# Eighteen barrier-separated passes of a graph and product-key kernel become one unrolled stream

## The chip, the cores and the metric

The kernel runs on one core of one Trainium2 chip. Its engines are TensorE (PE), VectorE (DVE), ScalarE (ACT), GpSimd (POOL) and SyncE (SP), each with its own instruction queue; they wait for each other on semaphores. The metric is the device time of one execution in microseconds (us), lower is better. The kernel before takes 10988.02 us, median of 3 runs (10987.12 to 10988.55).

## The reference, cut to what matters

The input is 64 graphs of 128 nodes with 128 features (`x`) and an adjacency matrix of 128 by 128 each. Eight layers follow one another; each adds to `x` what it computes of the normalised `x`:

```python
x = x + _L0_gnn_ref(_layernorm(x, axis=-1), adj, ...)    # convolution, distances, gated update
x = x + _L0_ffn_ref(_layernorm(x, axis=-1), ...)         # 8 experts, 2 of them used
x = x + _L1_gnn_ref(_layernorm(x, axis=-1), adj, ...)    # masked attention over nodes
x = x + _L1_ffn_ref(_layernorm(x, axis=-1), ...)         # 6 experts of 3 layers
x = x + _L2_gnn_ref(_layernorm(x, axis=-1), adj, ...)    # masked attention
x = x + _L2_ffn_ref(_layernorm(x, axis=-1), ...)         # product-key memory, below
x = x + _L3_gnn_ref(_layernorm(x, axis=-1), adj, ...)    # neighbour sum, 2 layers
x = x + _L3_ffn_ref(_layernorm(x, axis=-1), ...)         # 8 experts of width 512
```

The product-key memory decides the time. For each node and each of 8 heads it finds the 16 best of 16384 keys (as pairs of 128 by 128 half keys), fetches the 16 rows of a key table and a value table, and adds them up with softmax weights; an attention among the 128 nodes of a graph uses these sums as its keys and values:

```python
k = jnp.einsum('bnhk,bnhkd->bnhd', kv_scores, keys_table[ind])
v = jnp.einsum('bnhk,bnhkd->bnhd', kv_scores, values_table[ind])
sim = jnp.einsum('bihd,bjhd->bhij', q, k)
...
```

Per graph that is 128 nodes x 8 heads x 16 rows, each of 1 KB (key and value side by side).

## The kernel before

A tile is one graph: 128 nodes in the 128 partitions. Four tiles make a group, handled side by side as 128 by 512 data; there are 16 groups. `one_pass` runs up to three groups at different depths: the current one (`front`: l0gnn, l0ffn, l1gnn, l1ffn, l2gnn, search), the one before it (`gather`: the fetches and the four attentions) and the one before that (`tail`: the last tile's attention, l3gnn, l3route, l3experts, store). Passes 0 and 1 are written out, passes 2 to 15 are a hardware loop (`nc.Fori(2, GROUPS)`), passes 16 and 17 are written out again. Every pass is a Block and ends in an all-engine barrier that sets all semaphores back to zero, so that every pass waits on the same values.

A tile needs 128 fetches ("gathers"), one per head and rank: `gather_pool` (L1115 and after) issues them from POOL, each bringing 128 rows of 1 KB into one of `RING = 24` slots of `ring`. For each, `sum_dve` (L1130 and after) has DVE multiply the slot by its weight and add it to the accumulator `kv` (L1141 for the first of a head, L1144 for the others). POOL may be at most 24 gathers ahead of the finished sums (`sums_done`). `kv` has two halves, so tile t may be summed only when attention t-2 has read its half.

DVE's program interleaves these sums with the stages: a call `fill(n)` stands wherever a stage has a wait, and raises a count of sums due by `n * PACE`; the sums due are then written there. Before an attention, all sums of its tile are forced. The indices come from `search_dve` (the best 16 half keys) and `lookup_dve` (the best 16 pairs of a tile; L1069 writes its indices): tiles 0 and 1 of a group are looked up at the end of the group's own pass ("early", with the l3 experts of the oldest group between the steps), tiles 2 and 3 in the next pass inside l0ffn and l1ffn ("late").

The order within a full pass is: last attention of the oldest group, l0gnn, l0ffn with a late lookup, l1gnn, attention 0, l1ffn with a late lookup, l2gnn, l3gnn, attention 1, search, attention 2, l3route, early with l3experts. SP loads `x` and the adjacency at the start of a pass (L1380, L1381), and at its end stores the oldest group (L1386) and waits for that (L1387). After the last sum DVE and ACT copy `x_mid` to `x_old`, `x_cur` to `x_mid` and so on (L1471, L1473), then comes the barrier. All matrix products go through a helper (L348), transposes of the normalised x through L344.

Of the kernel before, what the change touches and what calls it, by code (L numbers as in the profile page):

```python
# [16 lines left out]
GROUPS = B // GRAPHS  # L32
# [11 lines left out]
PACE = 0.8  # L44
# [39 lines left out]
class Steps:  # L84

    def __init__(self, sem, names):
        self.sem = sem
        self.value = {n: k + 1 for k, n in enumerate(names)}
        self.count = len(names)  # L90

    def at(self, name, turn=0):

        return self.value[name] + turn * self.count

def build(nc, x_d, adj_d, table_d, wbig_d, cols_d, rows_d, b2_d, out_d):
# [3 lines left out]
    with ExitStack() as ctx:  # L101
# [40 lines left out]
        x_cur = sb("x_cur", [P, T])  # L142
        x_mid = sb("x_mid", [P, T])
        x_old = sb("x_old", [P, T])
        adj_row = sb("adj_row", [P, T])
        adjT = sb("adjT", [P, T])
        adjT_mid = sb("adjT_mid", [P, T])
        adjT_old = sb("adjT_old", [P, T])
        xn = sb("xn", [P, T])
        xnT = sb("xnT", [P, T])  # L150
        xnT_mid = sb("xnT_mid", [P, T])
# [5 lines left out]
        bn_st = sb("bn_st", [P, GRAPHS, 6])  # L157
        bn_mv = sb("bn_mv", [P, GRAPHS, 2])
        std = sb("std", [P, GRAPHS])
        rstd = sb("rstd", [P, GRAPHS])  # L160
        tmps = sb("tmps", [P, 7 * T])
        tmp = [tmps[:, k * T:(k + 1) * T] for k in range(7)]
        h1pad = sb("h1pad", [P, GRAPHS, P + 2 * PAD])

        sml = [sb(f"sml{k}", [P, GRAPHS, 8]) for k in range(5)]
        idx8 = sb("idx8", [P, GRAPHS, 8], U32)
        col4 = [sb(f"col4{k}", [P, GRAPHS]) for k in range(4)]
        expert_wT = sb("expert_wT", [8, T])

        coord, coord_sq, sq_row, coord_m2 = tmp[5][0:3, :], tmp[4][0:3, :], tmp[6][0:1, :], expert_wT[0:3, :]  # L170
# [8 lines left out]
        cand = tmp[4][:, 0:HEADS * CAND].rearrange("p (h c) -> p h c", h=HEADS)  # L179
        fscore, pos, posf, fidx = (tmp[6][:, k * PER_TILE:(k + 1) * PER_TILE].rearrange("p (h k) -> p h k", h=HEADS)  # L180
# [14 lines left out]
        xq_last = sb("xq_last", [P, P])  # L195

        ps = [ctx.enter_context(nc.psum_tensor(f"ps{k}", [P, 512], F32))[:] for k in range(8)]

        code = ps[5][:, 0:HEADS * CAND].rearrange("p (h c) -> p h c", h=HEADS)
# [4 lines left out]
        x_in = sem("x_in")  # L204
# [6 lines left out]

        def steps(stage, pe, act, dve):
            return tuple(Steps(sem(f"{stage}_{e}"), n) for e, n in (("pe", pe), ("act", act), ("dve", dve)))

        LN_P, LN_A, LN_D = ["xnT"], ["std", "xnT"], ["var", "xn"]
        G0 = steps("l0gnn", ["adjT", *LN_P, "h1", "s", "sq", "conv", "dist", "msg", "nmp", "gh", "r", "z", "gi", "o"],
                   ["adjT", *LN_A, "h1", "s", "s2", "sq", "xconv", "exp", "msg", "nmp", "r", "z", "n"],
                   [*LN_D, "conv", "A", "pre_n", "o", "x"])

# [50 lines left out]
        def x_of(e, experts):  # L270
# [3 lines left out]
        F0 = moe_steps("l0ffn", ["gate"], [], [], 8, 2, 2)  # L274
        F1 = moe_steps("l1ffn", ["rh", "gate"], ["rh", "exp", "exp2"], ["max", "gap"], 6, 1, 3)
        F3 = moe_steps("l3ffn", ["gate", "xn2T"], ["exp", "std2", "xn2T"], ["max", "var2", "xn2"], 8, 4, 2)
        G1 = steps("l1gnn", [*LN_P, "hT", "h", "hA", "e", "hp"], [*LN_A, "hT", "h", "hA", "exp", "hp", "coeff"],
                   [*LN_D, "e", "att", "logit", "x"])
        G2 = steps("l2gnn", [*LN_P, "v", "q", "k", "s", "pT", "oT", "y"], [*LN_A, "v", "q", "k", "exp", "pT", "oT"],
                   [*LN_D, "s", "p", "x"])  # L280
        blk = range(8)
        PK = steps("search", [*LN_P, *[n for b in blk for n in (("q", b), ("sim", b, 0), ("sim", b, 1))]],
                   [*LN_A, *[n for b in blk for n in (("q", b), ("sim", b))]],
                   [*LN_D, *[("top", b) for b in blk], "num"])

        EARLY = steps("early", [], ["w"], [(n, g) for g in (0, 1) for n in ("gap", "idx")])
        LATE = steps("late", [], [("w", 2), ("w", 3)], [(n, g) for g in (2, 3) for n in ("gap", "idx")])
        AT = steps("attend", ["q0", "q1", "k0", "k1", "s0", "s1", "pT0", "pT1", "o0", "o1", "y"],
                   ["q0", "q1", "k0", "k1", "e0", "e1", "pT0", "pT1", "o0", "o1"],
                   ["s0", "s1", "p0", "p1", "x"])  # L290
        G3 = steps("l3gnn", [*LN_P, "agg", "h0", "h1", "y"], [*LN_A, "h0", "h1"], [*LN_D, "h", "x"])

        def v4(ap):
            return ap.rearrange("p (g d) -> p g d", g=GRAPHS)
# [4 lines left out]
        class Chain:  # L299
# [13 lines left out]
        def ln_dve(dve, ch, S, x, out, fill):  # L313
            Pe, A, D = S
            for g in range(GRAPHS):
                ins = nc.vector.bn_stats(bn_st[:, g, :], tok(x, g))  # L316
            ch.link(ins)
            for g in range(GRAPHS):
                ins = nc.vector.bn_aggr(bn_mv[:, g, :], bn_st[:, g, :])  # L319
# [1227 lines left out]
```

## Time and profile before

| what | value |
|---|---|
| median of 3 runs | 10988.02 us |
| the profiled execution | 10973.91 us, its span 10972.1 us |
| granted TensorE clock, mean | 0.663 |
| POOL busy | 7903.6 us (72% of the span), 8192 gathers |
| DVE busy | 7654.5 us (70%) |
| PE busy | 4988.6 us (45%) |
| ACT busy | 2358.4 us (21%) |
| HBM | 100 GB/s over the span |

The page's busy share is an average: POOL is not busy in pass 0 (no gathers yet) and in pass 17 (none left). Its idle time consists of a short step between two gathers, of the stretch at either end, and of the ends of passes. An instruction row of the timeline gives start, duration and, in brackets, the idle time of the engine before it with what ended it.

### The profile page before, as it was taken

The page shows a single profiled execution, that of the slowest core. Times are in us where ns is not written, and L with a number is a line of the kernel's source. Part 1 is how long each engine was busy: PE and PEld are TensorE (multiplying, and loading weights), DVE is VectorE, ACT ScalarE, POOL GpSimd, SP SyncE. Part 2 cuts the span into 40 slices and gives each one's busy share as a digit, 9 for nine tenths or more (in the row PEclk, how much of TensorE's full clock was granted, in tenths as well). Part 3 has the DMA queues.
Part 4 walks back from the last instruction along what each step waited for, and adds up shares of the span by engine and source line. Part 5 has one row for each costly group of instructions (what it writes and reads, how often), then busy time and mean ns, then how long its engine had stood idle before and what let it go on. Part 6 is the DMA issues. An engine that isn't in the chain of part 4 may idle for free. (4 is left out here: it accounts for less than half of the span.)

```text
span 10972.1 us, 94667 instructions
## 1 busy us (share of the span) xinstructions
PE 4988.6 (45%) x21440; PEld 3377.2 (31%) x21440; DVE 7654.5 (70%) x28283; ACT 2358.4 (21%) x4413; POOL 7903.6 (72%) x8205
## 2 busy tenths in 40 slices
PE   6432545354454535445364454535445364454205
PEld 3221333242333323323232333323323233333104
DVE  4775686777768676686777768676686777768634
ACT  2211222122222212222122222212222122222102
POOL 0577777777777777777777777777777777777774
PEclk7655667576666667666576666667666576666657
DMA  1233333333333333333333333333333333333332
GB/s 47 80 103 105 103 105 103 104 104 104 104 104 104 104 104 104 104 105 103 104 104 104 104 104 104 104 104 104 104 104 103 104 104 104 103 103 104 104 105 62
DMA packets 419804, 1106.17 MB, mean 101 GB/s; under 512 B 131897, under 2 KB 156609, under 8 KB 418754
## 3 DMA queue, kind: packets, MB, share of 16 engines
q0 software_dynamic: 393216, 1074.27, 34.1%
q1 hardware_dynamic: 25922, 24.91, 0.7%
q14 instruction: 478, 3.92, 0.1%
q8 instruction: 188, 3.08, 0.1%
HBM read 1094.46 MB, written 4.19 MB: 100 GB/s over the span
## 5 line engine op out<-in xcount | busy, mean ns | idle before, releaser
L1123 POOL DMA_INDIRECT ring<-in_table_dram,idx_cur x8192 | 7901.7, 965 | 2950.5 <-issue 2465.8
L1144 DVE SCALAR_TENSOR_TENSOR kv<-ring,wgt_cur,kv 128x256 f32<-128x256 f32 x7680 | 3476.3, 481 | 2316.5 <-DMA ring<-in_table_dram,idx_cur 2275.3
L348 PE MATMUL ps<-wbig,tmps 128*128 128x128 f32 (+1 forms) x8832 | 1267.2, 326 | 998.9 <-ACT tmps L968 761.7
L348 PEld LDWEIGHTS ps<-wbig,tmps 128*128 128x128 f32 (+1 forms) x8832 | 1205.7, 236 | 1602.1 <-ACT tmps L968 944.1
L348 PE MATMUL ps<-xnT,wbig 128*128 128x512 f32 (+2 forms) x1248 | 928.3, 842 | 55.6 <-ACT xnT L338 43.2
L344 PE MATMUL ps<-ident,xn 128*128 128x128 f32 x512 | 142.5, 433 | 1237.4 <-DVE xn L325 1237.4
L528 ACT ACTIVATE tmps<-ps,cols 128x512 f32<-128x512 f32 x608 | 417.8, 687 | 1099.2 <-PE ps L348 1099.2
L348 PE MATMUL ps<-xnT_mid,wbig 128*128 128x128 f32 x768 | 176.5, 423 | 874.4 <-DVE place L1012 592.5
L1141 DVE TENSOR_SCALAR kv<-ring,wgt_cur 128x256 f32<-128x256 f32 x512 | 180.3, 357 | 446.7 <-DMA ring<-in_table_dram,idx_cur 432.2
L344 PEld LDWEIGHTS ps<-ident,xn 128*128 128x128 f32 x512 | 91.3, 216 | 1268.7 <-DVE xn L325 1264.6
L348 PEld LDWEIGHTS ps<-xnT_mid,wbig 128*128 128x128 f32 x768 | 165.1, 326 | 885.7 <-issue 873.1
L973 ACT COPY simb<-ps 128x512 f32<-128x512 f32 x256 | 137.4, 589 | 1164.8 <-DVE place L1012 1102.0
L348 PE MATMUL ps<-xq_last,wbig 128*128 128x128 f32 x256 | 59.9, 428 | 688.3 <-issue 457.4
L348 PE MATMUL ps<-at_k,wbig 128*128 128x512 f32 x512 | 301.9, 675 | 121.9 <-DVE at_k L550 121.9
L348 PE MATMUL ps<-at_q,wbig 128*128 128x512 f32 x512 | 309.9, 698 | 63.0 <-DVE at_q L550 63.0
L1199 ACT ACTIVATE at_q<-ps 128x512 f32<-128x512 f32 x64 | 38.2, 597 | 1382.4 <-PE ps L348 1382.4
L348 PE MATMUL ps<-tmps 128*128 128x128 f32 x1280 | 230.9, 341 | 226.5 <-DVE tmps L840 176.1
L1063 DVE TENSOR_TENSOR simb<-ps,tmps 128x1600 f32<-128x1600 f32 (+1 forms) x192 | 327.7, 1707 | 2.3
L1066 DVE TENSOR_REDUCE tmps<-simb 128x32 f32<-128x1600 f32 (+1 forms) x192 | 326.6, 1701 | 0.2
L348 PEld LDWEIGHTS ps<-xnT,wbig 128*128 128x128 f32 (+2 forms) x1248 | 255.3, 248 | 227.3 <-issue 108.3
L348 PE MATMUL ps<-tmps,wbig 128*128 128x512 f32 x480 | 300.7, 738 | 14.6 <-DVE tmps L1274 14.6
L539 DVE SCALAR_TENSOR_TENSOR x_cur<-ps,sml,x_cur 128x128 f32<-128x128 f32 x896 | 251.7, 344 | 59.2 <-PE ps L348 47.9
(252 smaller groups left out, 9085.6 us busy)
## 6 DMA issues: line engine op xcount, KB each, us to landing
ring<-in_table_dram,idx_cur POOLq DMA_INDIRECT x8192, 2.8
wbig<-in_wbig_dram SPq DMA_DIRECT2D x1, 10027.0 KB, 29.7
x_cur<-in_x_dram SPq DMA_DIRECT2D x16, 256.0 KB, 4.1
adj_row<-in_adj_dram SPq DMA_DIRECT2D x16, 256.0 KB, 5.1
out_dram<-x_old SPq DMA_DIRECT2D x16, 256.0 KB, 3.1
wbig<-in_wbig_dram SPq DMA_DIRECT2D x1, 1793.5 KB
cols<-in_cols_dram SPq DMA_DIRECT2D x1, 202.5 KB
rows<-in_rows_dram SPq DMA_DIRECT2D x1, 2.6 KB
```

Of the source, the lines that this page charges most:

```text
L344: ins = nc.tensor.transpose(tok(ps[0], g), tok(xn, g), ident)
L348: return nc.tensor.matmul(out, lhsT, rhs, start=start, stop=stop, skip_group_check=True)
L528: nc.scalar.activation(hidden[n % 3], ps[n % 2], ACT.Gelu, bias=C(bias, n)).then_inc(A.sem, 1)
L539: ins = nc.vector.scalar_tensor_tensor(tok(x, g), tok(ps[2 + e % 2], g), sml[4][:, g, e:e + 1], tok(x, g), ALU.mult, ALU.add)
L973: ins = nc.scalar.copy(simb[:, b % 2, 4 * hh:4 * hh + 4, :], v4(ps[2 + hh]))
L1063: ch.link(nc.vector.tensor_tensor(look, code[:, hs, 0:n].unsqueeze(2).to_broadcast(shape), posf[:, hs, ks].unsqueeze(3).to_broadcast(shape ...
L1066: ch.link(nc.vector.tensor_reduce(fidx[:, hs, ks], look, AXX, ALU.min, apply_absolute_value=True))
L1123: pool.indirect_dma_start(ring[:, n % RING, :], None, table_d, bass.IndirectOffsetOnAxis(idx_cur[:, c:c + 1], 0))\
L1141: nc.vector.tensor_scalar(acc, ring[:, n % RING, :], w, None, ALU.mult).then_inc(sums_done, 1)
L1144: nc.vector.scalar_tensor_tensor(acc, ring[:, n % RING, :], w, acc, ALU.mult, ALU.add)\
L1199: nc.scalar.mul(at_buf[f][0], ps[at_bank[f][0]], float(P) ** -0.5).then_inc(A.sem, 1)
```

## The change

- The passes become one stream: `order` lists the steps of 18 passes, and each engine's program is written out from end to end in one Block. The hardware loop, the barriers between passes and the reset of semaphores go; every semaphore counts on (`Steps` gets a `base`), and every wait has its own value.
- `x`, the transposed adjacency and the query data no longer move between buffers: `x_bufs` and `adjT_bufs` have three rotating buffers, `xq_bufs` two. The copies of L1471, L1473 and ACT's three go. A group's buffer is that of the group three before it.
- SP's order is: x of pass p, a wait for l2gnn's use of the adjacency of the group before, adjacency of pass p, then (from p = 2) a wait for the l3 experts of group p-2, its store, and a wait for the store.
- Lookups, weights and attentions have a signal per tile (`lookup[t]`, `attend[t]`). POOL waits for the indices of each tile by itself, and its 8192 gathers are one list. Weights of the two early tiles are made separately.
- The last attention of the oldest group moves from ahead of l0gnn to behind it.
- `PACE` goes from 0.8 to 0.88, and `fill` caps what is due: at most the tiles that are looked up, and at most `AHEAD = 8` sums past the tile of the next attention. What the cap takes is not due later.

```diff
-PACE = 0.8
+PACE = 0.88
+AHEAD = 8
...
+        x_bufs = [sb(f"x{k}", [P, T]) for k in range(3)]
...
+        def x_of_group(gr):
+            return x_bufs[gr.number % 3][:, 0:gr.size * P]
...
         def gather_pool(pool):
-            for n in range(GRAPHS * PER_TILE):
+            for n in range(B * PER_TILE):
                 t, k, h = n // PER_TILE, n % PER_TILE // HEADS, n % HEADS
-                if n % PER_TILE == 0 and t >= 2:
-                    pool.wait_ge(LATE[2].sem, LATE[2].at(("idx", t)))
+                if n % PER_TILE == 0:
+                    pool.wait_ge(lookup[t][2].sem, lookup[t][2].at("idx"))
                 if n >= RING:
                     pool.wait_ge(sums_done, n - RING + 1)
...
-            pool.wait_ge(sums_done, GRAPHS * PER_TILE)
-            pool.dma_reset(range(ring_full[0].num, ring_full[-1].num + 1))
...
-        one_pass(0, True, False, False)
-        one_pass(1, True, True, False)
-        with nc.Fori(2, GROUPS) as i:
-            one_pass(i, True, True, True)
-        one_pass(GROUPS, False, True, True)
-        one_pass(GROUPS + 1, False, False, True)
...
+        def pass_of(p):
...
+            out += [("l0gnn", cur)] if cur else []
+            out += [("attend", old.tiles[-1])] if old else []
+            out += [("l0ffn", cur, late[0] if late else None)] if cur else [("late", t) for t in late]
+            out += [("l1gnn", cur)] if cur else []
+            out += turn(0)
+            out += [("l1ffn", cur, late[1] if late[1:] else None), ("l2gnn", cur)] if cur else []
+            out += [("l3gnn", old)] if old else []
+            out += turn(1)
+            out += [("search", cur)] if cur else []
+            out += turn(2)
+            out += [("l3route", old)] if old else []
+            out += [("early", cur, old)] if cur else [("l3experts", old)]
+            return out
+
+        order = [step for p in range(PASSES) for step in pass_of(p)]
...
+            @block.sync
+            def _(sp):
+                for p in range(PASSES):
+                    if p < len(groups):
+                        gr = groups[p]
+                        here = slice(gr.first, gr.first + gr.size)
+                        sp.dma_start(v4(x_of_group(gr)), x_d[here].rearrange("g n d -> n g d"))\
+                            .then_inc(x_in[p % 3], 16)
+                        if p >= 1:
+                            last, name = END_OF[p - 1]["adj"]
+                            sp.wait_ge(last.sem, last.at(name))
+                        sp.dma_start(v4(adj_row_buf[:, 0:gr.size * P]), adj_d[here].rearrange("g n m -> n g m"))\
+                            .then_inc(adj_in, 16)
...
+                    if p >= 2:
+                        gr = groups[p - 2]
+                        here = slice(gr.first, gr.first + gr.size)
+                        last, name = END_OF[p - 2]["l3experts"]
+                        sp.wait_ge(last.sem, last.at(name))
+                        sp.dma_start(out_d[here].rearrange("g n d -> n g d"), v4(x_of_group(gr))).then_inc(x_out, 16)
+                        sp.wait_ge(x_out, 16 * (p - 1))
...
+                def sums(upto):
+
+                    while done[0] < min(looked[0] * PER_TILE, (attended[0] + 2) * PER_TILE, upto):
+                        sum_dve(dve, done[0])
+                        done[0] += 1
+
+                def fill(n):
+
+                    ahead = (attended[0] + 1) * PER_TILE + AHEAD
+                    due[0] = max(min(due[0] + n * PACE, looked[0] * PER_TILE, ahead), done[0])
+                    sums(int(due[0]))
+
+                for step in order:
+                    kind, what = step[:2]
+                    if kind == "attend":
+                        sums((what + 1) * PER_TILE)
+                        attend_dve(dve, ch, what, fill)
+                        attended[0] += 1
...
+        nc.all_engine_barrier()
```

## Rows read from the trace of the kernel before

**Rows 1.** The page's part 1: busy us, share of the span, instructions.

```profile
span 10972.1 us, 94667 instructions
PE 4988.6 (45%) x21440; PEld 3377.2 (31%) x21440; DVE 7654.5 (70%) x28283; ACT 2358.4 (21%) x4413; POOL 7903.6 (72%) x8205
```

**Rows 2.** Groups by line, POOL: operation, count, busy us, mean ns, idle before.

```profile
L1123 POOL DMA_INDIRECT ring<-in_table_dram,idx_cur x8192 | 7901.7, 965 | 2950.5 <-issue 2465.8 <-DVE kv L1144 479.5 <-DVE kv L1141 5.2
```

**Rows 3.** Waits of DVE: us in total, times, longest us.

```profile
DVE kv L1144 <- DMA ring<-in_table_dram,idx_cur: 2275.3, 3062, 3.0
```

**Rows 4.** Busy time by stretch: passes 1, 7 and 16, gathers alone.

```profile
341.00:990.00 649.00, 219.34 (x876) 143.91 (x876) 448.43 (x1644) 103.99 (x203) 493.03 (x512) 0.60 0.36 105
4289.00:4939.00 650.00, 311.83 (x1340) 210.99 (x1340) 475.02 (x1763) 147.80 (x276) 494.16 (x512) 0.67 0.36 104
10210.00:10855.00 645.00, 132.58 (x704) 106.75 (x704) 317.25 (x846) 67.30 (x148) 488.79 (x512) 0.59 0.37 105
```

**Rows 5.** Timeline of POOL: first gathers after three ends of passes.

```profile
994.90 0.95 POOL L1123 DMA_INDIRECT ring<-in_table_dram,idx_cur  x1 [4.88 <-issue]
...
4947.27 0.94 POOL L1123 DMA_INDIRECT ring<-in_table_dram,idx_cur  x1 [8.42 <-issue]
...
10210.43 0.94 POOL L1123 DMA_INDIRECT ring<-in_table_dram,idx_cur  x1 [4.93 <-issue]
```

**Rows 6.** Timeline of DVE and POOL: end of pass 0, first gather.

```profile
317.20 0.29 DVE L1069 TENSOR_TENSOR idx_cur<-tmps,head_base 128x128 uint32<-128x128 f32 x1
...
341.29 1.10 POOL L1123 DMA_INDIRECT ring<-in_table_dram,idx_cur  x1 [338.55 <-issue]
```

**Rows 7.** Timeline, POOL, DVE and PE: last gather, last sum, last attention.

```profile
10853.94 0.95 POOL L1123 DMA_INDIRECT ring<-in_table_dram,idx_cur  x1 [0.30 <-issue]
...
10856.66 0.48 DVE L1144 SCALAR_TENSOR_TENSOR kv<-ring,wgt_cur,kv 128x256 f32<-128x256 f32 x1 [0.66 <-DMA ring<-in_table_dram,idx_cur]
...
10858.77 3.67 PE L348 MATMUL ps<-xq_last,wbig 128*128 128x128 f32 x16 [57.85 <-PEq L1474]
10862.27 1.04 PE L1169 MATMUL ps<-ident,kv 128*128 128x128 f32 x8
...
10864.80 0.69 DVE L1224 TENSOR_TENSOR at_s<-ps,causal 128x512 f32<-128x512 f32 x1 [7.32 <-PE ps L348]
...
10876.03 0.87 DVE L316 BATCH_NORM_STATS2 bn_st<-x_old 128x6 f32<-128x128 f32 x4
```

**Rows 8.** Groups of DVE in 5490.3 to 5576.0: the sums during early.

```profile
L1144 DVE SCALAR_TENSOR_TENSOR kv<-ring,wgt_cur,kv 128x256 f32<-128x256 f32 x67 | 28.9, 481 | 5.0 <-DMA ring<-in_table_dram,idx_cur 4.4
```

**Rows 9.** Timeline of DVE and SP: end of early in pass 7, store.

```profile
5574.41 0.48 DVE L1144 SCALAR_TENSOR_TENSOR kv<-ring,wgt_cur,kv 128x256 f32<-128x256 f32 x1 [0.41 <-DMA ring<-in_table_dram,idx_cur]
5574.82 1.12 DVE L539 SCALAR_TENSOR_TENSOR x_old<-ps,sml,x_old 128x128 f32<-128x128 f32 x4
...
5576.10 0.40 SPq L1386 DMA_DIRECT2D out_dram<-x_old  x1
```

**Rows 10.** The page's part 6: DMA issues, KB each, median us to landing.

```profile
x_cur<-in_x_dram SPq DMA_DIRECT2D x16, 256.0 KB, 4.1
...
out_dram<-x_old SPq DMA_DIRECT2D x16, 256.0 KB, 3.1
```

**Rows 11.** Timeline of DVE: l0gnn of pass 0, its first instruction, the next stage's.

```profile
14.58 0.87 DVE L316 BATCH_NORM_STATS2 bn_st<-x_cur 128x6 f32<-128x128 f32 x4 [4.04 <-DMA x_cur<-in_x_dram]
...
66.54 0.87 DVE L316 BATCH_NORM_STATS2 bn_st<-x_cur 128x6 f32<-128x128 f32 x4
```

**Rows 12.** The same two of pass 7, where sums stand between.

```profile
4974.62 0.87 DVE L316 BATCH_NORM_STATS2 bn_st<-x_cur 128x6 f32<-128x128 f32 x4
...
5038.90 0.87 DVE L316 BATCH_NORM_STATS2 bn_st<-x_cur 128x6 f32<-128x128 f32 x4
```

**Rows 13.** Groups of DVE in 5038.9 to 5100.6: the sums during l0ffn.

```profile
L1144 DVE SCALAR_TENSOR_TENSOR kv<-ring,wgt_cur,kv 128x256 f32<-128x256 f32 x43 | 19.0, 481 | 6.9 <-DMA ring<-in_table_dram,idx_cur 6.5
```

**Rows 14.** Groups of DVE in 5316.7 to 5452.5: the sums during search.

```profile
L1144 DVE SCALAR_TENSOR_TENSOR kv<-ring,wgt_cur,kv 128x256 f32<-128x256 f32 x99 | 43.3, 476 | 9.9 <-DMA ring<-in_table_dram,idx_cur 9.8
```

More of the change, by code:

```diff
@@ L84, with __init__, at @@
 class Steps:
-    def __init__(self, sem, names):
+    def __init__(self, sem, names, base):
         self.sem = sem
[L89 to L94, printed above, removed]
+        self.value = {n: base + k + 1 for k, n in enumerate(names)}
+    def at(self, name):
+        return self.value[name]
+class Group:
+    def __init__(self, number, first, size):
+        self.number, self.first, self.size = number, first, size
+        self.tiles = range(first, first + size)
 def build(nc, x_d, adj_d, table_d, wbig_d, cols_d, rows_d, b2_d, out_d):
@@ L272, in x_of, with adjT_of_group, xq_of_group @@
             return ("x", e) if e < experts - 1 else "x"
[L274 to L291, printed above, removed]
+        lookup = [steps("lookup", [], ["w"], ["gap", "idx"]) for _ in range(B)]
+        attend = [steps("attend", ["q0", "q1", "k0", "k1", "s0", "s1", "pT0", "pT1", "o0", "o1", "y"],
+                        ["q0", "q1", "k0", "k1", "e0", "e1", "pT0", "pT1", "o0", "o1"],
+                        ["s0", "s1", "p0", "p1", "x"]) for _ in range(B)]
+        groups = [Group(n, sum(SIZES[:n]), size) for n, size in enumerate(SIZES)]
+        def x_of_group(gr):
+            return x_bufs[gr.number % 3][:, 0:gr.size * P]
+        def adjT_of_group(gr):
+            return adjT_bufs[gr.number % 3][:, 0:gr.size * P]
+        def xq_of_group(gr):
+            return xq_bufs[gr.number % 2][:, 0:gr.size * P]
         def v4(ap):
-            return ap.rearrange("p (g d) -> p g d", g=GRAPHS)
+            return ap.rearrange("p (g d) -> p g d", d=P)
         def tok(ap, g):
@@ L1026, in sums_of_pairs, with lookup_dve @@
             return ins
-        def lookup_dve(dve, ch, fill, g, S, between=lambda s: None):
-            Pe, A, D = S
+        def lookup_dve(dve, ch, fill, t, between=lambda s: None):
+            Pe, A, D = lookup[t]
+            g = t - group_of(t).first
             sums_of_pairs(cand, CAND_RECTS, score[:, g, 0], score[:, g, 1])
@@ new lines, in build, with end_of @@
+        order = [step for p in range(PASSES) for step in pass_of(p)]
+        def end_of(step):
+            kind, what = step[:2]
+            if kind == "attend":
+                return [(attend[what][2], "x")]
+            if kind == "late":
+                return [(lookup[what][2], "idx")]
+            if kind == "early":
+                out = [(lookup[what.tiles[:2][-1]][2], "idx")]
+                return out + ([END_OF[step[2].number]["l3experts"]] if step[2] else [])
+            if kind == "l3route":
+                return []
+            return [END_OF[what.number][kind]]
```

1730 lines of the change are left out of this document (864 added, 866 removed).

## Prediction

> **What bounds the kernel now.** I read the page's shares first: POOL is busy 72% of the span and DVE 70% [rows 1], so by the average neither binds. The group of POOL's one hot line says more: 8192 gathers of 965 ns each, and 2950.5 us of idle time before them [rows 2]. To see where that idle time lies I took a pass by itself: 512 gathers take 650 us in pass 7, 649 in pass 1 and 645 in pass 16 [rows 4], which is 1.27 us per gather (650 / 512), although DVE is busy 475 us of that stretch in pass 7 and only 317 us in pass 16. A gather takes 0.95 us and is followed by an idle step of 0.30 us that waits for nothing [rows 7]; the rest is somewhat longer gathers. DVE on its side waited 3062 times for a gathered row to land, never over 3.0 us [rows 3]. So inside a pass POOL's stream of gathers ends last, and the sums follow it. POOL's only longer gaps are the 15 ends of passes: 4.88 us at the first, 4.93 at the last, and 13 between of which the row at 4947.27 stands for all (8.4 to 8.7 us) [rows 5]. The span is then 341.3 us until the first gather [rows 6], 8192 x 1.269 = 10397 us of gathers, the 15 gaps, and 117.2 us from the end of the last gather (10854.9) to the end [rows 7].
>
> **What goes.** Each end of a pass costs its gap less the normal 0.30 us step: 13 x (8.55 - 0.30) + 2 x 4.6 = 116.5 us. I take 117. What hid nothing there (copies, store, reset, barrier) no longer stands between two gathers: POOL's wait per tile is on indices that early writes while POOL still fetches the tile before, a tile being 128 x 1.27 = 162.5 us.
>
> The gap is 8.4 us where the hardware loop jumps back and 4.9 us where the pass is written out [rows 5]. The Trainium skill (Runtime: NRT & Kernel Launch, Instruction fetch mechanics) says that a taken branch breaks the sequential prefetch of instructions, while straight code streams in nearly for free. By that rule alone only the 13 jumps go, 13 x 3.5 = 46 us; the rows give the whole gap, because the remaining 4.9 us stand where nothing jumps. By the rule alone the sum below would be 71 us higher, 10991 us; since the rows speak against it, it has no chance of its own beyond a part of that of no change. A price of the longer program is not to be seen either: the written-out pass 1 has the pace of pass 7 [rows 4].
>
> **Front and tail.** Today gather 0 starts at 341.29, though the indices of tile 0 are written by 317.20 + 0.29 [rows 6]; with a signal per tile it starts there: 24 us gained. The ring holds 24 gathers = 30 us, and DVE's first sums come after the second lookup (20 us) and its weights (about 2 us), so the ring does not fill. At the end, the last attention today runs from its query products at 10858.77 to DVE's next stage at 10876.03; with those products done beforehand it runs from the key transposes (10862.27) on, which start at the last sum (10857.14) [rows 7]. That is 10876.03 - 10862.27 = 13.8 us instead of 18.9, 5 us gained. The copies cost DVE 0.85 us a pass, which hides beside gathers.
>
> **What is added: a place where POOL runs into its ring.** Here the new order and the cap meet. I counted the sums that each `fill` of a full pass places under `PACE` 0.88 and the cap: l0gnn 37, last attention 0, l0ffn 47, l1gnn 35, attention 0 46 (38 of them forced), l1ffn 52, l2gnn 41, l3gnn 18, attention 1 17, search 109, attention 2 19 (11 forced), l3route 17, early 74; together 512. Forced sums make DVE wait for POOL, so each pass is in step with POOL at attentions 0, 1 and 2. Of the three tiles that lie between, two have room. Search places 107 sums in 135.8 us today and loses 9.9 us of it to waits for gathers [rows 14], and has 162.5 us less some 18 for the attention. The stages between attentions 0 and 1 get 8 + 111 sums from their fills, the last 9 are forced, and today the same stages run without a gap of POOL's. The third stretch runs from attention 2 over l3route, early and l0gnn of the next group to the last attention, which now stands behind l0gnn. There the cap binds: 8 + 17 + 74 + 37 = 136 sums, eight past the tile, and none during the attention that follows. POOL may issue 136 + 24 = 160 gathers; number 161 waits for sum 137, which comes only in the l0ffn that follows. How late that is:
>
> Early does not fall behind. In 85.7 us it holds 67 sums of 28.9 us and 5.0 us of waits [rows 8], so 51.8 us of its own; with 74 sums at 0.43 us (28.9 / 67) it is 84 us, against 94 us (74 x 1.27) in which POOL fetches for them. So the last sum of early, number 99 of its tile, waits for its gather. From the end of gather 99:
> - sum 99 ends 2.3 us later (last gather and last sum: 10854.89 to 10857.14 [rows 7]);
> - the last expert's x follows 1.1 us after the sum, and the store is issued 0.2 us after that [rows 9];
> - the store takes 3.1 us to land and the load of x, now queued on SP behind it because the group three on uses the same buffer, 4.1 us [rows 10]; with 0.1 between, 7.3. DVE waits at l0gnn's first instruction (nothing is filled ahead of it), and all that is queued behind it waits too, sums included;
> - l0gnn without a sum takes 66.54 - 14.58 = 52.0 us [rows 11], and 64.3 us with 51 sums paced by POOL [rows 12]. Its waits on PE cover the new sums except some 1.5 us of those in the layer norm and after the convolution: 53.5;
> - the attention: 17.3 us (10858.77 to 10876.03) [rows 7] and 0.2 for the signal;
> - statistics of the next layer norm 1.3 us, and sum 137, 0.5.
>
> Together 83.7 us. POOL has 61 gathers (100 to 160) and a step for that, 61 x 1.27 + 0.3 = 77.8 us. So POOL stands still for about 6 us where it stood 8.4 before. Bounds: the attention lies between 13.8 us and the 18.9 from the last sum on [rows 7]; l0gnn between 52.0 and 58, which is 64.3 less the 14 sums that it no longer has, at 0.43 [rows 8, 11, 12]. That puts the stall between 1 (6 - 3.5 - 1.5) and 12 us (6 + 1.6 + 4.5); x, whose loads all run today in the gap without gathers, may land later than 4.1 us, which is a rival below. I take 6, from the nearest rows. It cannot turn into a gain below zero.
>
> L0ffn then runs with a full ring. It has 61.7 us with 43 sums and 6.9 us of waits today [rows 13], so 54.8 + 4 x 0.43 = 56.5 us for 47 sums, against 59.7 us in which POOL fetches 47: DVE frees slots as fast as POOL takes them, and no further stall follows. In l1gnn and at the forced sums it catches up.
>
> The stall needs an early with experts ahead of an l0gnn. That is so between passes 2 and 15: 13 times. In pass 1's early there are no experts and the x load waits for nothing; behind pass 15 there is no l0gnn. 13 x 6 = 78 us come back.
>
> **The sum.** 10973.9 - 117 - 24 - 5 + 78 = 10905.9 for the profiled execution, span 10904. The median of the runs stood 14.1 us above that execution, which I add: 10920 us, 0.6% below 10988.
>
> **Rivals.** *The stall stays out*: l0gnn and the attention are some 6 us shorter than the rows of pass 0 and of the tail say, or SP is faster. Then 10988 - 117 - 24 - 5 = 10842. For it speaks that half a dozen us in 84 decide; against it, that pass 0's l0gnn has neither sums nor gathers beside it, so that its 52.0 us are its own waits on PE and ACT.
>
> *Slower*: the load of x behind the store. Today no load of `x` runs beside gathers; if store and load, sharing the DMA engines with them (0.36 busy [rows 4]), take 15 us together instead of 7.3, the stall is 13.7 us, 178 us in all, and the time 10842 + 178 = 11020, 0.3% slower. Every us on that chain costs 13 us. It becomes slower than before from a stall of 11.2 us (146 / 13), slower by over 0.2% from 13. For it: nothing covers this wait. Against it: the store already runs beside gathers today and takes 3.1 us.
>
> *It does not do what it says*: the unrolled stream leaves the pace of gathers or adds a fetch cost of its own. At 1% on 1.27 us that is 104 us and eats the gain; passes 1 and 16 speak against it.
>
> **How the numbers follow.** What a measurement of this kernel can tell from no change is about 0.2%, 22 us. A stall of 3 to 9.5 us (10881 to 10966), the forecast: 0.42, faster. Under 3 us (10842 to 10881): 0.18, faster. 9.5 to 13 us, or a smaller stall with another loss (10966 to 11010): 0.20, same. Above, by the load of x (0.13) or by pace (0.07): 0.20, slower. The range 10842 to 11020 takes the bounds of the stall and leaves out some 2 in 10, mostly above.
>
> **What would show it.** POOL has no gap of 4 us at tile ends, and gather 0 starts near 317. If I am right, 13 gaps of 3 to 10 us stand 32 gathers into every fourth tile, ended by a DVE sum (L1144's or L1141's like), with the first sum of l0ffn as releaser; DVE shows 13 waits of 4 to 7 us for x. No gap there would mean the first rival; gaps over 13 us, with long waits for x, the second; a pace above 1.28 us between gaps, the third. Stalls at other attentions or at tile starts (indices late) would make the prediction wrong in a way that I have not priced.

## The result, and the profile after

| | before | after |
|---|---|---|
| time, median of 5 runs | 10988.02 us (10982.54 to 10994.08) | 11050.12 us (11039.18 to 11059.39) |
| ratio, 95% interval | | 1.0057 [1.0042, 1.0072] |
| span of the profiled execution | 10972.1 us | 11048.1 us |

The forecast was 10920 us, faster; the kernel became 62 us slower, above the range. The difference of the two spans is +75.9 us, and it can be split without a rest. The page's part 1 and the groups of the gathers and the sums, after:

```profile
span 11048.1 us, 94102 instructions
PE 5088.6 (46%) x21440; PEld 3471.6 (31%) x21440; DVE 7569.4 (69%) x28299; ACT 2351.5 (21%) x4379; POOL 8035.2 (73%) x8205
...
L1183 POOL DMA_INDIRECT ring<-in_table_dram,idx_cur x8192 | 8033.3, 981 | 2900.7 <-issue 1964.0
L1200 DVE SCALAR_TENSOR_TENSOR kv<-ring,wgt_cur,kv 128x256 f32<-128x256 f32 x7680 | 3387.1, 480 | 1801.9 <-DMA ring<-in_table_dram,idx_cur 1759.5
```

Against [rows 2], POOL's idle time before gathers fell by 49.8 us (2950.5 to 2900.7): what the change was made of, and what the prediction worked out, is nearly all in this column (it counts the wait ahead of the first gather too). But the same 8192 gathers were busy 131.6 us longer (7901.7 to 8033.3; 965 to 981 ns each), which no step of the prediction held. The tail gave 5.9 us (span less the end of the last gather: 117.2 before, 11048.1 - 10936.7 = 111.4 after), but one execution shows little here: the tails of the other traces below run from 110 to 120 us. -49.8 + 131.6 - 5.9 = 75.9.

The idle column first. POOL's timeline, at the first gather and early in tile 28 (start and length, and in brackets the idle time before it and its releaser):

```profile
319.61 1.13 POOL L1183 DMA_INDIRECT ring<-in_table_dram,idx_cur  x1 [316.88 <-DVE idx_cur L381]
...
5003.09 1.17 POOL L1183 DMA_INDIRECT ring<-in_table_dram,idx_cur  x1 [0.30 <-issue]
5011.61 0.94 POOL L1183 DMA_INDIRECT ring<-in_table_dram,idx_cur  x1 [7.34 <-DVE kv L1200]
```

Gather 0 starts 21.7 us earlier than in [rows 6], and the gaps at the ends of passes of [rows 5] are gone. In their place stand 13 gaps of 5.7 to 8.9 us, all at the 33rd gather of tiles 8, 12, ... 56 and all released by a sum, and three of 0.6 to 1.0 us; above the normal 0.30 us these 16 hold 88.7 us, where the 15 of before held 116.7. The chain that leads to the gap at 5011.61, from POOL's, DVE's and SyncE's timelines (the first row is gather 99 of tile 27), and DVE's two waits that belong to it (us in total, times, longest):

```profile
4925.34 0.95 POOL L1183 DMA_INDIRECT ring<-in_table_dram,idx_cur  x1 [0.30 <-issue]
...
4928.14 0.49 DVE L1200 SCALAR_TENSOR_TENSOR kv<-ring,wgt_cur,kv 128x256 f32<-128x256 f32 x1 [0.81 <-DMA ring<-in_table_dram,idx_cur]
4928.55 1.12 DVE L657 SCALAR_TENSOR_TENSOR x<-ps,sml,x 128x128 f32<-128x128 f32 x4
4929.69 0.38 SPq L1424 DMA_DIRECT2D out_dram<-x  x1
...
4932.76 0.37 SPq L1410 DMA_DIRECT2D x<-in_x_dram  x1
...
4936.09 0.87 DVE L443 BATCH_NORM_STATS2 bn_st<-x 128x6 f32<-128x128 f32 x4 [4.54 <-DMA x<-in_x_dram]
...
4990.56 0.69 DVE L577 TENSOR_TENSOR x<-x,ps 128x512 f32<-128x512 f32 x1 [1.09 <-PE ps L519]
4997.88 0.69 DVE L1280 TENSOR_TENSOR at_s<-ps,causal 128x512 f32<-128x512 f32 x1 [6.63 <-PE ps L305]
...
5009.68 0.87 DVE L443 BATCH_NORM_STATS2 bn_st<-x 128x6 f32<-128x128 f32 x4
5010.59 0.38 DVE L446 BATCH_NORM_AGGREGATE bn_mv<-bn_st 128x2 f32<-128x6 f32 x4
5010.89 1.24 DVE L1200 SCALAR_TENSOR_TENSOR kv<-ring,wgt_cur,kv 128x256 f32<-128x256 f32 x3
```

```profile
DVE kv L1200 <- DMA ring<-in_table_dram,idx_cur: 1759.5, 2388, 2.7
...
DVE bn_st L443 <- DMA x<-in_x_dram: 61.9, 14, 4.7
```

This is the forecast chain, link by link: last sum of early, last expert, store, load of x, l0gnn, attention, statistics, sum 137. Of the 14 waits of up to 4.7 us for x, 13 are those that the prediction named, and one is the first load's, as before [rows 11]; the waits for gathers became fewer than in [rows 3].

Now the busy column. A gather takes 0.946 us in the median in both kernels, but the slowest 5% begin at 1.10 us before and at 1.17 us after, and some are far above. The longest of the group of tiles 28 to 31 is the gather of 3.26 us here, with DVE beside it (in l1gnn; DVE's line is one unbroken row of 16 sums):

```profile
5072.17 0.95 POOL L1183 DMA_INDIRECT ring<-in_table_dram,idx_cur  x1 [0.30 <-issue]
5072.24 6.42 DVE L1200 SCALAR_TENSOR_TENSOR kv<-ring,wgt_cur,kv 128x256 f32<-128x256 f32 x16
5073.42 0.95 POOL L1183 DMA_INDIRECT ring<-in_table_dram,idx_cur  x1 [0.30 <-DVE kv L1200]
5074.67 1.25 POOL L1183 DMA_INDIRECT ring<-in_table_dram,idx_cur  x1 [0.30 <-DVE kv L1200]
5076.22 3.26 POOL L1183 DMA_INDIRECT ring<-in_table_dram,idx_cur  x1 [0.30 <-DVE kv L1200]
5079.79 0.95 POOL L1183 DMA_INDIRECT ring<-in_table_dram,idx_cur  x1 [0.30 <-issue]
```

DVE had 16 rows waiting in the ring and added them up without a pause, 5072.24 to 5078.66. The gather that started at 5076.22 ended at 5079.48, 0.8 us after the last of these sums. The three gathers ahead of it stood beside the same row and took 0.95, 0.95 and 1.25 us: the stop does not begin with the row, and what decides which gather is held is not shown. A gather of 2.5 to 4.1 us stands at the 82nd to 84th place of the first tile in all of groups 2 to 14. Over the whole trace a gather beside one sum alone takes 0.946 us in the mean, beside four sums and nothing else it is 131 ns longer (314 gathers), beside seven 2313 ns (10 gathers), beside ten 3499 ns (one).

### The profile page after: what moved, and what is told of

It is laid out like the page before. It is cut to its first block, busy times and chain, and to the rows that moved or that the text cites. A ratio compares the mean times of both kernels' runs of the same rounds, so it can differ in the third digit from the quotient of the medians.

```text
span 11048.1 us, 94102 instructions
## 1 busy us (share of the span) xinstructions
PE 5088.6 (46%) x21440; PEld 3471.6 (31%) x21440; DVE 7569.4 (69%) x28299; ACT 2351.5 (21%) x4379; POOL 8035.2 (73%) x8205
## 4 chain that ended last, share of the span: by engine, by line
DVE 27%; POOL 22%; PE 19%; issue 11%; DMA 10%; ACT 3%; DVEq 0%; SPq 0%; POOLq 0%
POOL ring L1183 22%; PE ps L305 16%; DMA ring<-in_table_dram,idx_cur 9%; DVE kv L1200 8%; DVE x L657 2%; DVE tmps L1107 1%; DVE tmps L378 1%; DVE place L1118 1%; DVE score L1104 1%; PE ps L1223 1%; DVE place L1115 1%; ACT tmps L1262 1%; PE ps L471 1%; DVE xn L452 1%; DVE simb L375 1%
## 5 line engine op out<-in xcount | busy, mean ns | idle before, releaser
L1183 POOL DMA_INDIRECT ring<-in_table_dram,idx_cur x8192 | 8033.3, 981 | 2900.7 <-issue 1964.0
L1200 DVE SCALAR_TENSOR_TENSOR kv<-ring,wgt_cur,kv 128x256 f32<-128x256 f32 x7680 | 3387.1, 480 | 1801.9 <-DMA ring<-in_table_dram,idx_cur 1759.5
L305 PE MATMUL ps<-xq,wbig 128*128 128x128 f32 (+1 forms) x1280 | 474.5, 545 | 983.6 <-DVE place L1118 653.0
L305 PE MATMUL ps<-xnT,wbig 128*128 128x512 f32 (+2 forms) x992 | 677.7, 781 | 44.9 <-ACT xnT L465 32.4
L1223 PE MATMUL ps<-ident,kv 128*128 128x128 f32 x512 | 124.3, 424 | 1237.8 <-DVE kv L1200 1237.8
L305 PEld LDWEIGHTS ps<-xq,wbig 128*128 128x128 f32 x1280 | 278.0, 317 | 1028.3 <-DVE place L1118 657.4
L1223 PEld LDWEIGHTS ps<-ident,kv 128*128 128x128 f32 x512 | 102.5, 224 | 1251.4 <-DVE kv L1200 1251.4
L657 DVE SCALAR_TENSOR_TENSOR x<-ps,sml,x 128x128 f32<-128x128 f32 x1408 | 395.2, 343 | 136.8 <-PE ps L305 124.8
L305 PEld LDWEIGHTS ps<-tmps 128*128 128x128 f32 x1280 | 242.3, 284 | 219.1 <-DVE tmps L958 115.3
L1256 ACT COPY at_k<-ps 128x512 f32<-128x512 f32 x64 | 37.5, 586 | 1267.0 <-PE ps L1223 1267.0
```

The source lines that it names most:

```text
L305: return nc.tensor.matmul(out, lhsT, rhs, start=start, stop=stop, skip_group_check=True)
L657: ins = nc.vector.scalar_tensor_tensor(tok(x, g), tok(ps[2 + e % 2], g), sml[4][:, g, e:e + 1], tok(x, g), ALU.mult, ALU.add)
L1183: pool.indirect_dma_start(ring[:, n % RING, :], None, table_d, bass.IndirectOffsetOnAxis(lookup_slot(idx_cur, t)[:, c:c + 1], 0))\
L1200: nc.vector.scalar_tensor_tensor(acc, ring[:, n % RING, :], w, acc, ALU.mult, ALU.add)\
L1223: ins = nc.tensor.transpose(chunk(banks[at_bank[f][1]], j), kv[:, t % 2, 4 * f + j, 0:P], ident)
```

## The experiments

Two theories for the 131.6 us. *Bursts*: while DVE runs sums without a pause, POOL cannot work on its gather; the cap and the wait of the last attention leave DVE with a full ring more often, and it clears it in bursts. *Long program*: the unrolled stream makes each gather dearer. Every kernel was compared with the kernel before in the same batch, and medians of the kernel before moved between 10981 and 10991 us; so ratios are given. The columns of gathers are those of the POOL group of each trace (as in [rows 2]), each of one profiled execution; that of kernel 4 took 11105 us, the longest of its four.

| kernel | time, us | ratio to before | gathers busy | idle before gathers |
|---|---|---|---|---|
| before | 10988 | 1 | 7901.7 | 2950.5 |
| the change | 11050 | 1.0057 [1.0042, 1.0072] | 8033.3 | 2900.7 |
| 1: pace 0.80, no cap | 10866 | 0.9891 [0.9874, 0.9907] | 7936.4 | 2813.1 |
| 2: pace 0.80, cap 8 | 10976 | 0.9994 [0.9985, 1.0004] | 8040.1 | 2816.4 |
| 3: attention ahead of l0gnn | 11001 | 1.0018 [1.0009, 1.0028] | 8000.3 | 2879.0 |
| 4: store twice | 11078 | 1.0087 [1.0070, 1.0103] | 8041.2 | 2938.7 |
| 5: change, memset behind every third sum | 10960 | 0.9973 [0.9962, 0.9983] | 7934.9 | 2905.9 |
| 6: no cap, the same | 10824 | 0.9849 [0.9832, 0.9865] | 7896.6 | 2810.6 |
| 7: before, the same | 10957 | 0.9969 [0.9959, 0.9980] | 7880.5 | 2953.8 |
| 8: change, memset behind every sum | 10929 | 0.9944 [0.9927, 0.9960] | 7902.2 | 2909.0 |
| 9: no cap, memset behind every sum | 10817 | 0.9845 [0.9828, 0.9861] | 7883.1 | 2814.3 |
| 10: pace 0.88, no cap | 10977 | 0.9990 [0.9980, 1.0000] | 8014.1 | 2837.8 |

**A gather beside one kind of DVE work.** The program holds nothing but gathers and DVE's operations:

```
two_sbuf: scalar_tensor_tensor(kv, src, w, kv)       one_psum: scalar_tensor_tensor(kv, bank, w, kv)
to_psum:  scalar_tensor_tensor(bank, src, w, kv)     one_sbuf: tensor_scalar(kv, src, w)
all_psum: tensor_scalar(bank, bank, w)               256 gathers beside 900 or 1000 of one kind, or none
```

> Leaves the computation out: nine phases of 256 gathers of 128 rows from the same table, issued as in the kernel, each phase beside one kind of back-to-back work on DVE: none; a sum with two SBUF inputs into SBUF; the same with one input in PSUM; with two SBUF inputs into PSUM; a scaling SBUF to SBUF with one input; a scaling PSUM to PSUM; sums and PSUM scalings in turn; three sums and one PSUM scaling in turn; none. Theory 'bursts' by a resource that POOL and DVE share: the gather takes about 0.95 us beside none and beside PSUM to PSUM, and a multiple of it (2 us or more, as far as the changed kernel's gathers over a row of 7 to 10 sums show) beside sums with two SBUF inputs; with one short operation in between it comes back to under 1.2 us. Rival 'the gather only looks long because the ring is full or the descriptors wait': 0.95 us in all phases.

Busy time by stretch, one stretch for each of the first seven phases: none, two_sbuf, one_psum, to_psum, one_sbuf, all_psum, and two_sbuf with all_psum in turn (window, its length, then DVE's and POOL's busy us with the number of instructions; the last three columns are not used here). Below them one gather of the second phase:

```profile
1.60:321.50 319.90, 5.35 (x10) 242.15 (x256) 1.00 0.37 108
324.60:995.10 670.50, 356.07 (x900) 592.85 (x256) 1.00 0.17 50
998.10:1317.70 319.60, 319.60 (x817) 241.94 (x256) 1.00 0.36 105
1350.80:2021.40 670.60, 356.12 (x900) 592.91 (x256) 1.00 0.17 50
2024.50:2344.20 319.70, 312.28 (x1000) 241.99 (x256) 1.00 0.36 105
2347.40:2667.00 319.60, 319.60 (x817) 241.94 (x256) 1.00 0.36 105
2700.20:3092.30 392.10, 354.21 (x900) 314.42 (x256) 1.00 0.29 85
...
330.29 351.20 POOL L153 DMA_INDIRECT ring<-in_table_dram,idx  x1 [0.30 <-issue]
```

Alone, 256 gathers are busy 242 us. Beside back-to-back sums with two SBUF inputs the first four gathers went through, and the fifth stood for 351.20 us, until all 900 sums were through; it made no difference whether these wrote to SBUF or to PSUM. With one input in PSUM, with a single input from SBUF, or with PSUM alone, DVE could be just as busy (319.60 of 319.60 us) and the gathers took their 242 us. With a PSUM scaling in every second place they took 314 us. I had expected a multiple of 0.95 us, not a full stop. The rival by which a gather only looks long falls: nothing but the number of SBUF inputs differs between the second and the third row.

The Trainium skill (SBUF — State Buffer, Who interferes with whom) states such a rule: a VectorE instruction with two SBUF inputs takes the second one through a read interface that it shares with GpSimd instructions that read SBUF, and this is locked and not divided. These rows agree that it is a lock. The page gives it for the length of one instruction; here one gather was held over 886 instructions in a row.

**What lets a gather in.** The same with small operations between the sums, or with waits.

```
+ every 2nd (4th) place: memset(tiny[:, n % 8])          # one column, SBUF
+ every 2nd (4th) place: tensor_scalar(bank[:, 256:257], bank[:, 257:258], w)
+ every sum (every 4th) waits for the end of the one before
+ tensor_tensor of 128 columns, two SBUF inputs;  max of 128 columns
```

> Leaves the computation out: nine phases of 256 gathers, as in the first measurement of this kind, each beside one kind of work on DVE: none; sums with a memset of one column in every second place; in every fourth place; sums with a scaling of one PSUM column in every second place; in every fourth; sums that each wait for the end of the one before; sums of which every fourth waits so; additions of 128 columns with two SBUF inputs, back to back; the maximum of 128 columns, back to back. If the shared resource is held by an unbroken row of instructions with two SBUF inputs and let go as soon as one without them, or a pause, stands between, then all phases but the additions run at 0.95 to 1.5 us a gather, and the additions stop POOL for their whole length (over 200 us). If it takes a pause of some length, the phases with one column leave the gathers stopped for some 300 us and only the waits let them through.

Stretches: none; memset in every second and in every fourth place; PSUM column in every second; a wait before each sum; additions of two SBUF inputs; maximum:

```profile
1.60:321.50 319.90, 5.35 (x10) 242.17 (x256) 1.00 0.36 108
324.60:644.40 319.80, 187.22 (x900) 242.12 (x256) 1.00 0.36 105
647.30:967.70 320.40, 280.71 (x900) 242.68 (x256) 1.00 0.35 105
969.90:1436.80 466.90, 234.90 (x900) 389.20 (x256) 1.00 0.24 72
1875.20:2210.30 335.10, 312.25 (x640) 257.38 (x256) 1.00 0.34 100
2584.40:3091.30 506.90, 202.40 (x1000) 429.24 (x256) 1.00 0.22 66
3094.20:3413.90 319.70, 289.87 (x1500) 242.00 (x256) 1.00 0.36 105
```

A memset of one column in every fourth place is enough: 242.7 us for 256 gathers. Its price on DVE is small: a sum with a memset behind it takes 416 ns (187.22 us for 450), a sum in an unbroken row 396 (356.07 for 900). A one-column operation on PSUM is not enough, against the expectation: one gather stood 126.7 us beside it in every second place and 103.4 us in every fourth. So an instruction without two SBUF inputs does not always end the stop, and what exactly ends it stays open. Plain additions stop POOL as the sums do (one gather stood 188.2 us); the maximum, with one input, does not.

**1 and 2: the constants.**

```diff
-PACE = 0.88
-AHEAD = 8
+PACE = 0.8
+AHEAD = 128      # first kernel; 8 in the second
```

> The changed stream with two constants: the pace of sums 0.80 as in the kernel before, and the cap AHEAD at 128, which then never binds; order, signals and buffers are the change's. Both theories: the 13 stalls of POOL (88 us) go, since sums now run during the last attention (about 21 of them). Theory 'bursts' (gathers are stretched while DVE runs many sums back to back, and the cap makes such bursts): the pace between gaps falls from 1.285 to about 1.27 us, 11050 - 88 - 125 = about 10835 us. Rival 'long program' (the unrolled stream itself makes each gather dearer): the pace stays at 1.285, 11050 - 88 = 10962 us.

> The changed stream with the pace constant 0.80 instead of 0.88, the cap AHEAD left at 8. Fewer sums are placed by the fills (475 instead of 483 at the end of early) and more are forced ahead of attentions: 45, 19 and 21 instead of 38, 9 and 11. The stall in the last attention stays (none of its sums may be placed: still 8 past the tile), about 13 x 7 us. Theory 'bursts': more forced sums in a row stretch more gathers, pace 1.29 us or above, about 11080 us. Rival 'long program': the pace stays at 1.285, about 11050 us. If the constant 0.88 itself were to blame, the pace falls to 1.27 and the time to about 10930 us.

The first gave 10866 us, near the 10835 us of *bursts*, with no gap of POOL over 0.45 us behind the first gather: the gains of the prediction's first part are real, and its first rival, 10842, is nearly reached. The rest is the gathers: 7936 busy, 35 more than before.

The second is the more telling one. With the cap on, the gathers are as long as in the change (8040 us), but the stalls, 88.7 us in the change, shrink to 3.0 us in all, where I had expected 13 of 7 us to stay. The reason is in the count of sums: at 0.80 early ends with sum 91 of its tile and not 99, so the chain starts eight gathers, 10 us, earlier in POOL's stream, and l0gnn holds eight sums more, some 3 us. That leaves 7 us, just the stall. So under the cap the stall came from `PACE`, and at pace 0.80 the longer gathers (104 us: 8040.1 - 7936.4) came from `AHEAD`. The two do not simply add: at pace 0.88 without the cap (kernel 10) the stall is nearly gone too, but the gathers are only 19 us shorter than in the change.

**3: the order undone.**

```diff
-            out += [("l0gnn", cur)] if cur else []
             out += [("attend", old.tiles[-1])] if old else []
+            out += [("l0gnn", cur)] if cur else []
```

> The change with one order undone: the last attention of the group before stands ahead of l0gnn again, so the load of x has the forced sums (29 in front of that attention) and the attention as its cover. Pace 0.88 and cap 8 as in the change. Forced sums ahead of attentions are then 29, 0, 9 and 11 instead of 0, 38, 9 and 11; no sum is placed in the attention that follows l1gnn, but 18 us without sums are less than the 30 us that the ring holds. The 13 stalls of 6 to 7 us should go: 88 us. Theory 'bursts': the forced sums are then awaited one by one instead of run from a full ring, so the pace falls too, to about 1.27: 10840 us. Rival 'long program': pace 1.285, 10962 us.

A miss by 160 us. The wait for x went (one wait, 3.5 us, where the change has 14 with 61.9), and so did the stalls at the old place. But the cap bites elsewhere now: sum 136 falls into l1gnn, the fills behind it and the whole next attention stay empty. I had counted the attention's 18 us without sums and left out the end of l1gnn. The attention ends with a full ring, and POOL stood still for 67.3 us in all: 10.6 us there, and 56.7 us in the l1ffn that follows, up to 4.0 us at a time, where DVE runs ten sums, waits for PE and comes to the next sums 10.8 us later:

```profile
5811.76 2.86 DVE L1200 SCALAR_TENSOR_TENSOR kv<-ring,wgt_cur,kv 128x256 f32<-128x256 f32 x7
5818.80 0.09 DVE L782 MEMSET sml<- 128x32 f32 x1 [4.18 <-PE ps L305]
...
5825.41 1.67 DVE L1200 SCALAR_TENSOR_TENSOR kv<-ring,wgt_cur,kv 128x256 f32<-128x256 f32 x4
5826.16 0.94 POOL L1183 DMA_INDIRECT ring<-in_table_dram,idx_cur  x1 [3.96 <-DVE kv L1200]
```

The sums behind this make 15 gathers of some 3.3 us, beside seven sums each, so the busy column falls by only 33 us.

**4: the store twice.**

```diff
-                        sp.dma_start(out_d[here]..., v4(x_of_group(gr))).then_inc(x_out, 16)
-                        sp.wait_ge(x_out, 16 * (p - 1))
+                        for k in range(2):
+                            sp.dma_start(out_d[here]..., v4(x_of_group(gr))).then_inc(x_out, 16)
+                            sp.wait_ge(x_out, 32 * (p - 2) + 16 * (k + 1))
```

> The change with one cost doubled: SyncE stores each finished group twice (same data, same place) and waits for both, and the load of the next group's x stands behind both. Nothing else is touched. If the 13 stalls are the chain that leads from early over store, load of x, l0gnn and attention, each grows by one store and its wait, 2.9 to 3.2 us: stalls of about 10 instead of 6.8 us, DVE's waits for x of about 7.5 us instead of 4.5, and 13 x 3.1 = 40 us more, about 11090 us. If something else holds POOL there, the time stays at 11050 us.

DVE's wait for x and the gap that answers to the one of 7.34 us:

```profile
DVE bn_st L443 <- DMA x<-in_x_dram: 94.0, 14, 7.8
...
5031.52 0.95 POOL L1183 DMA_INDIRECT ring<-in_table_dram,idx_cur  x1 [10.07 <-DVE kv L1200]
```

The waits for x grew by 32 us, the idle time before gathers by 38 us (2.9 us for each of 13), the ratio by 0.0030, which is 33 us. The chain over store and load is shown: each us on it costs about 13.

**5 to 9: bursts broken up, nothing else.** DVE clears one column of a spare buffer behind every third sum; 8 and 9 do so behind every sum. 5 and 8 are the change with this alone, 7 the kernel before, 6 and 9 kernel 1.

```diff
+            if n % 3 == 2:                                      # 8 and 9: always
+                nc.vector.memset(spacer[:, n // 3 % 8:n // 3 % 8 + 1], 0.0)
```

> The change with one addition: behind every third sum DVE sets one column of a spare buffer to zero (about 60 ns), which breaks the rows of sums with two SBUF inputs. Order, pace 0.88, cap 8 and the unrolled stream stay. Theory 'bursts': gathers are no longer stretched by sums, which cost 185 of the 290 us of gather time above 0.946 us; the pace falls to between 1.251 and 1.265 us (16 to 28 us per 1000 gathers, 165 to 280 us in all), the 13 stalls stay and grow by 1 to 2 us each since POOL reaches its ring's edge sooner: 10800 to 10900 us. Rival 'long program': the pace stays at 1.285, about 11050 us.

> The stream at pace 0.80 with the cap out of the way (10866 us), with the same memset behind every third sum. Theory 'bursts': pace 1.273 to about 1.255 to 1.262, 100 to 150 us less: 10720 to 10770 us, if DVE then keeps up without stalls of POOL; a stall that comes back at the ends of passes would show as gaps. Rival: no effect, 10866 us.

> The kernel before with nothing but the same memset behind every third sum: its own passes, loop, order and pace. Theory 'bursts': its pace of 1.269 us falls to between 1.251 and 1.26 as well, 70 to 145 us less, 10840 to 10915 us, with the ends of passes as they are. If the stretching of gathers were a matter of the unrolled stream alone, nothing changes: 10985 us.

> The change (pace 0.88, cap 8) with the memset of one column behind every sum instead of every third. If the rest of the stretching (191 us of gather time above 0.946 with the memset behind every third, 152 with the cap away) is still the rows of two and three sums, it falls to 130 us or less: pace 1.266 or below, stalls 7 to 9 us each, 10900 us or less. If what is left belongs to DVE's other instructions with two SBUF inputs, the pace stays at 1.273 and DVE's extra 5461 memsets make it no faster: 10950 to 10980 us.

> Pace 0.80, cap out of the way, memset behind every sum. By the first reading of the run before: pace from 1.2686 towards 1.26, 40 to 70 us less than 10824: 10755 to 10785 us. By the second: 10824 us or a little above, for the extra memsets.

The groups of the gathers in 8 and in 9:

```profile
span 10929.0 us, 102294 instructions
...
L1184 POOL DMA_INDIRECT ring<-in_table_dram,idx_cur x8192 | 7902.2, 965 | 2909.0 <-issue 1972.5 <-DVE kv L1201 593.5 <-DVE idx_cur L382 316.5
```

```profile
L1184 POOL DMA_INDIRECT ring<-in_table_dram,idx_cur x8192 | 7883.1, 962 | 2814.3 <-issue 1977.8 <-DVE kv L1201 492.7 <-DVE idx_cur L382 318.8
```

With 8192 memsets the change's gathers take 7902.2 us, 131 us less. Only DVE's rows were broken; the order, the cap, the stalls (97 us) and the program stayed, and this program has 102294 instructions to the change's 94102. *Long program* falls: the longer program has the shorter gathers. The traces without memsets agree: a gather with no DVE instruction beside it takes 0.946 us in the mean before (182 gathers) and after (754).

That this is, to within a us, what the gathers took before the change (7901.7) is chance, since the kernel before has rows of its own: with a memset behind every third sum it takes 7880.5 us (7) and the change 7934.9 (5), 54 us apart. The traces say how much is shown: gathers beside sums alone hold 44 us above 0.946 us each before the change and 125 after, 81 of the 131.6 us. The other 51 lie in gathers with DVE's other instructions beside them, alone or mixed with sums. Whether those with two SBUF inputs hold POOL as sums do was not tried in this kernel.

Of the expectations, 5 to 7 promised at least 165, 100 and 70 us less; the gathers fell by 98, 40 and 21, and all three times lie above their ranges. 8 and 9 came out between their two readings: memsets behind every sum gain a further 33 and 14 us of gathers, but do not bring them to 0.946 us as they do in the small program. In 9, 133 us above that are left (7883 - 8192 x 0.946), 99 of them in gathers with DVE's other instructions beside them. Kernel 7 gains 0.3%, so the kernel before had the same loss, less of it. 9 is the lowest time here, 1.55% under the kernel before; the intervals do not tell it from 6.

**10: no cap, pace 0.88.**

```diff
-AHEAD = 8
+AHEAD = 128
```

> The change with the cap alone taken away (AHEAD 128), pace 0.88. DVE's places for sums then run ahead of POOL: the count reaches the 512 looked-up sums in the middle of early, so the second half of early (about 40 us) holds no sum, and the next one stands behind the load of x in l0gnn: POOL, with 24 rows of ring (30 us), should stand still for some 15 us in each of 14 passes. Inside the passes each sum waits for its own gather, so rows of sums are rare: pace about 1.262. Together 11050 - 89 - 190 + 14 x 15 = about 10980 us. If the cap were not what makes the bursts, the pace stays at 1.285.

The time came out as expected by luck, for wrong reasons. POOL stood still for only 27 us and not 210, but the gathers took 8014 us, 1.283 us each with their step and not 1.262. POOL and DVE behind the end of early:

```profile
9583.51 6.41 DVE L1200 SCALAR_TENSOR_TENSOR kv<-ring,wgt_cur,kv 128x256 f32<-128x256 f32 x16
...
9585.51 5.24 POOL L1183 DMA_INDIRECT ring<-in_table_dram,idx_cur  x1 [0.30 <-DVE kv L1200]
```

The ring did cover the end of early, as far as POOL's waits go, but for some 2 us a pass. Then DVE, some 20 rows behind, ran 16 of these sums in a row, and one gather took 5.24 us; in most passes such a gather stands at this place. The cap is therefore not the only way to a burst: this stretch without sums left one behind it although the ring covered it.

## Why the prediction was wrong

- *What bounds the kernel*: right. POOL's stream of gathers binds in every kernel here: what changes in its two columns changes the span, and DVE goes on waiting for gathered rows (2388 times after the change).
- *Pass ends (-117), front (-24), tail (-5)*: right. The old gaps are gone; the front gave 21.7, the tail 5.9 us, the latter within what tails differ by from trace to trace.
- *The rule of the Trainium skill* (Runtime: NRT & Kernel Launch, Instruction fetch mechanics) by which only the jumps' 46 us would go: the trace has no gap at a pass end any more, so the row was the right guide.
- *The new stall (+78: 13 x 6)*: right in place, count, cause and nearly in size: 13 gaps of 6.7 us in the mean above the normal step. From the end of gather 99 (4926.29) to the gather released (5011.61) it took 85.3 us where I had 83.7, and POOL had 78.3 us of gathers and step where I had 77.8. Store and load were 0.9 us shorter than from [rows 10]; l0gnn to its last addition (55.2) and the attention (18.4) together 2.6 longer. What I missed is that, under the cap, eight sums by `PACE` decide it (kernel 2).
- *The pace between gaps*: this step failed. I carried 8192 x 1.269 over as if it belonged to POOL alone, and gave nothing for "the rest is somewhat longer gathers". It became 1.285, +131 us. I saw that l0ffn starts with a full ring and wrote that DVE catches up in l1gnn and at the forced sums; there the catching up, priced at nothing, is what stops POOL: the 16 sums at 5072.24 stand in that l1gnn. Some 81 of the 131 us stand beside sums alone; the rest, beside DVE's other instructions, stays open. My argument that DVE may be busy 475 us in one pass and 317 in another at the same pace [rows 4] had the wrong measure: not DVE's busy share counts, but unbroken rows of instructions with two SBUF inputs. In the kernel before, 3062 of the 7680 sums of L1144 waited for their gathers, which breaks the rows [rows 3]; after, 2388.
- *Third rival*: its sign, a pace above 1.28 us, came, and its size is close (priced at 104 us), but its cause, fetching, is wrong, so the closeness is luck. I had weighed its chance by passes 1 and 16 [rows 4], which speak of program length only.

With the 13 stalls as measured (88.7 less 1.4 us of the three small gaps), the gathers, the front and the tail, the prediction's sum becomes 10905.9 + (87.3 - 78) + 131.6 + 2.3 - 0.9 = 11048 us for the profiled execution, which took 11050.1.

## What to carry to other kernels

If one engine's work is priced as a constant, look at the spread of its durations and at what stood beside the long ones, and price the catching up behind every stretch that a buffer covers: a ring hides the wait, not the burst after it. Where POOL issues indirect DMAs beside DVE, keep DVE's instructions with two SBUF inputs from running in long unbroken rows: in the small program one operand in PSUM or a one-column memset in every fourth place was enough, and in this kernel a memset behind every sum gave 131 us back. A constant that paces one engine against another decides where the last sum before a chain stands: under the cap, eight sums were worth 86 us of stalls.
